# Block sets in the last stage of graph attention: seven sets of eight in place of two halves and the whole

### Which function is being tuned?

```python
h = jnp.maximum(_layernorm(x), 0.0)
# gat_conv, with a self loop for every node:
logits = leaky(a_src[src] + a_dst[dst] + a_edge)
ex = jnp.exp(logits - segment_max(logits, dst)[dst])
alpha = ex / segment_sum(ex, dst)[dst]
out = segment_sum(alpha[:, :, None] * xs[src], dst).reshape(N, 3 * 64) + gat_bias
# the chain at the end
y = layer_norm(h + (out @ w1 + b1)) * ln1_g + ln1_b
y = layer_norm((y @ w2 + b2) + y) * ln2_g + ln2_b
x = x + y
h = jnp.maximum(_layernorm(x), 0.0)
# the next layer multiplies h three times by a matrix of edge counts
```

### What was edited?

Every loop over `HALVES` in the stage becomes one over `SETS`, seven sets of which six have eight blocks and the last has one. The operations behind the second product, which took all 49 blocks at once, go through the same seven sets. The exponentials, the roots on ScalarE and the semaphores are counted per set.

```diff
-            for (lo, hi), sem in zip(HALVES, gathered):
+            for (lo, hi), sem in zip(SETS, gathered):
                 for b in range(lo, hi):
                     pool.indirect_dma_start(sums[:, b, :], ...).then_inc(sem, 16)
...
-            root(nc, act, t, var, std, 3)
-            root(nc, act, t, var, std, 4)
+            for turn in range(1, 3):
+                for g, (lo, hi) in enumerate(SETS):
+                    root(nc, act, t.some(lo, hi), var, std, turn * len(SETS) + g + 1)
...
-            for g, (lo, hi) in enumerate(HALVES):      # combination of the softmax parts, and the first norm
+            for g, (lo, hi) in enumerate(SETS):
...
-            link(nc.vector.tensor_tensor(z[:, :, :], z[:, :, :], y[:, :, :], ALU.add))
-            layer_norm(nc, link, dve, y[:, :, :], z[:, :, :], t, var, std, 3)
-            link(nc.vector.tensor_tensor(y[:, :, :], y[:, :, :], wide(4), ALU.mult))
-            link(nc.vector.tensor_tensor(y[:, :, :], y[:, :, :], wide(5), ALU.add))
-            link(nc.vector.tensor_tensor(m.x[:, :, :], m.x[:, :, :], y[:, :, :], ALU.add))
-            layer_norm(nc, link, dve, m.h[:, :, :], m.x[:, :, :], t, var, std, 4)
-            link(nc.vector.tensor_scalar(m.h[:, :, :], m.h[:, :, :], 0.0, None, ALU.max))
+            for g, (lo, hi) in enumerate(SETS):
+                of = lambda v: v[:, lo:hi, :]
+                link(nc.vector.tensor_tensor(of(z), of(z), of(y), ALU.add))
+                layer_norm(nc, link, dve, of(y), of(z), t.some(lo, hi), var, std, len(SETS) + g + 1)
+                link(nc.vector.tensor_tensor(of(y), of(y), wide(4, hi - lo), ALU.mult))
+                link(nc.vector.tensor_tensor(of(y), of(y), wide(5, hi - lo), ALU.add))
+                link(nc.vector.tensor_tensor(of(m.x), of(m.x), of(y), ALU.add))
+            for g, (lo, hi) in enumerate(SETS):
+                of = lambda v: v[:, lo:hi, :]
+                layer_norm(nc, link, dve, of(m.h), of(m.x), t.some(lo, hi), var, std, 2 * len(SETS) + g + 1)
+                link(nc.vector.tensor_scalar(of(m.h), of(m.h), 0.0, None, ALU.max))
             counts(110, GATES)
```

More of the change, by code:

```diff
@@ L1015, in phase_gat_out @@
         ps_y = s.ps("ps_y", [P, 2, 512])
-        gathered = [s.sem(f"gathered{g}") for g in range(len(HALVES))]
+        gathered = [s.sem(f"gathered{g}") for g in range(len(SETS))]
         loaded, padded, folded, fold_taken = (s.sem(n) for n in ("loaded", "padded", "folded", "fold_taken"))
@@ L1023, in phase_gat_out @@
         sums_h = sums[:, :, 0:HEADS * D].rearrange("p b (h w) -> p b h w", h=HEADS)
-        starts = {lo: g + 1 for g, (lo, hi) in enumerate(HALVES)}
+        starts = {lo: g + 1 for g, (lo, hi) in enumerate(SETS)}
         block = ctx.enter_context(nc.Block())
@@ L1106, in _ @@
                 nc.scalar.copy(right[:, b % 2, :], ps_r[:, b % 2, 0:P]).then_inc(block_taken, 1)
-            for g, (lo, hi) in enumerate(HALVES):
+            for g, (lo, hi) in enumerate(SETS):
                 root(nc, act, t.some(lo, hi), var, std, g + 1)
```

### Where does the old version spend its time?

How to read it: one execution, slowest core, us unless ns; L and a number is a source line. 1 busy time by engine, 2 the same in 40 slices (tenths; PEclk the granted TensorE clock), 3 DMA queues, 4 the chain that set the end, 5 groups by cost and what they waited for, 6 DMA issues and landing times. The chain is left out here.

```text
span 8237.1 us, 83800 instructions
## 1 busy us (share of the span) xinstructions
PE 4458.7 (54%) x22318; PEld 2844.4 (35%) x22318; DVE 4737.7 (58%) x8617; ACT 787.8 (10%) x2276; POOL 4949.0 (60%) x5013
## 2 busy tenths in 40 slices
PE   2166666666666666241001999734444444437999
PEld 2155454454444444230000544422222222222224
DVE  6699999999999999678800000123333333335554
ACT  1011111111111111010000000001111111100000
POOL 6777777777777777777775000177777777760000
PEclk9555555555555555555555999756666666658998
DMA  9633333333333333300002988433433334334332
GB/s 326 232 97 101 96 101 97 96 101 96 99 99 97 101 96 100 96 1 0 0 0 71 385 313 316 150 101 105 106 104 105 105 104 107 104 74 132 120 116 74
DMA packets 463688, 973.09 MB, mean 118 GB/s; under 512 B 161870, under 2 KB 246854, under 8 KB 443199
## 3 DMA queue, kind: packets, MB, share of 16 engines
q1 hardware_dynamic: 299184, 831.57, 28.0%
q0 software_dynamic: 160848, 118.47, 9.4%
q10 hardware_dynamic: 3496, 21.03, 0.8%
HBM read 597.56 MB, written 373.05 MB: 118 GB/s over the span
## 5 line engine op out<-in xcount | busy, mean ns | idle before, releaser
L125 POOL DMA_INDIRECT adj<-gr_value,gr_cell x1568 | 1556.9, 993 | 491.8 <-issue 481.0
L754 POOL DMA_INDIRECT ga_rows<-table,all_src x1568 | 1532.5, 977 | 491.6 <-issue 470.0
L1258 POOL DMA_INDIRECT em_rows<-table,em_index x1568 | 1479.3, 943 | 486.7 <-issue 456.3
L120 DVE TENSOR_SCALAR_CACHE_REDUCE gr_same<-gr_key,gr_query 128x784 bf16<-128x784 f32 (+31 forms) x1568 | 1186.1, 822 | 1.7 <-issue 1.3
L1343 PE MATMUL li_acc<-li_adj,li_parts 128*64 128x512 f16 (+1 forms) x5733 | 674.7, 372 | 783.0 <-DMA li_adj<-adj 761.5
L1694 DVE TENSOR_TENSOR_SCAN em_run<-em_flags,em_run,em_ps_m 128x512 f32<-128x512 bf16 x196 | 250.9, 1280 | 1336.3 <-PE em_ps_m L1675 1336.3
L1242 PE MATMUL ga_ps_r<-all_ident,ga_scaled 128*128 128x128 f32 x2352 | 582.9, 419 | 763.0 <-DVE ga_run L932 763.0
L1242 PE MATMUL em_ps_r<-all_ident,em_rows 128*128 128x128 f32 x784 | 218.6, 434 | 1116.9 <-DMA em_rows<-table,em_index 1116.9
L932 DVE TENSOR_TENSOR_SCAN ga_run<-ga_keep,ga_entry,ga_ps_r 128x512 f32<-128x512 bf16 x588 | 729.7, 1271 | 70.5 <-DVE ga_entry_d L927 38.1
L1242 PEld LDWEIGHTS ga_ps_r<-all_ident,ga_scaled 128*128 128x128 f32 x2352 | 473.1, 223 | 852.1 <-issue 835.8
L1242 PE MATMUL ga_ps_b<-all_ident,ga_run 128*128 128x128 f32 x2352 | 584.3, 398 | 300.9 <-ACT ga_back L817 300.9
(11 more groups left out here) (351 smaller groups left out, 6367.8 us busy)
## 6 DMA issues: line engine op xcount, KB each, us to landing
li_adj<-adj SPq DMA_DIRECT2D x147, 1632.0 KB, 8.9
sums_heads<-ga_back SPq DMA_DIRECT2D x196, 800.0 KB, 3.6
adj<-gr_zero SPq DMA_DIRECT2D x102, 784.0 KB, 4.7
filled<-gr_zero SPq DMA_DIRECT2D x196, 256.0 KB
em_fill<-filled SPq DMA_DIRECT2D x196, 256.0 KB, 3.5
em_flags<-flags SPq DMA_DIRECT2D x392, 128.0 KB, 3.5
sums<-em_back SPq DMA_DIRECT2D x196, 256.0 KB, 2.1
dt_adj<-adj SPq DMA_DIRECT2D x49, 896.0 KB, 4.7
```

Source lines behind the costliest of these rows:

```text
L120: return nc.vector.tensor_scalar(self.same[:, slot, 0:upto], self.key[:, run, 0:upto], self.query[:, run, at], 0.0, ALU.is_equal, ALU.add, ...
L125: return pool.indirect_dma_start(d["adj"], bass.IndirectOffsetOnAxis(self.cell[:, run, e:e + 1], 0), self.value[:, run, e:e + 1], None)
L754: pool.indirect_dma_start(rows[:, b, u * TW:(u + 1) * TW], None, d["table0"], bass.IndirectOffsetOnAxis(m.src[:, c * U + u:c * U + u + 1], ...
L1258: pool.indirect_dma_start(rows[:, b, slot(u) * D:(slot(u) + 1) * D], None, table, bass.IndirectOffsetOnAxis(index[:, b, u:u + 1], 0)).then ...
```

### How fast was the old version?

| what | value |
|---|---|
| median of three runs (lowest, highest) | 8215.89 us (8214.93, 8238.06) |
| the profiled execution: time, span | 8238.96 us, 8237.1 us |
| POOL, gathers of the stage (first start, end) | 3425.0 to 3495.5 us |
| POOL, last write into `adj` starts | 4475.6 us |
| DVE busy over the span | 4737.7 us (58%) |
| POOL busy over the span | 4949.0 us (60%) |

### What was predicted before the run?

POOL was taken to bound the stage, its writes and gathers losing 63 us beside DVE's operations; about 22 us would remain, so 41 us go, giving 8175 us, range 8157 to 8200.

### Faster or slower?

New time over old: 0.9945, so faster.

The kernel with seven sets takes 8183.02 us (median of five, 8180.63 to 8209.53). The kernel before, in the runs on the same chip, takes 8238.06 us (8214.93 to 8243.73). The ratio is 0.9945, 95% interval 0.9927 to 0.9963: faster by over 0.3%.

What follows compares the result with a forecast made beforehand.

Steps and rivals of the forecast that it cites:

- VectorE's own time isn't on the path: In this stage, 60 to 100 us more of DVE are taken by the slack and the lead of the counts.
- gets in at the second boundary: With sets of eight, a POOL write gets in 1.46 us on, losing 0.20 us in place of 0.5 to 2.2.
- The strongest way to slower: POOL misses boundaries between short linked operations, 2.9 us per write; 47 writes lose 78 us, 8231 us; slower had chance 0.02.
- The sum: POOL's loss to DVE in the stage falls from 63 to about 22 us, so 41 us go: 8175 us.
- the first term: POOL's loss before the change: 54 us in 736 writes and about 9 us in 49 gathers, together 63 us.
- the remaining 22 us: POOL's loss after the change: 93 writes lose 19 us, partial waits add a few, about 22 us.
- all 186 operations as one row: The chain's 31 operations per set, 186 in all, take 136 us, with 93 writes losing 19 us.

Runs made afterwards that it cites:

- halves everywhere: The kernel before the change, with halves of 24 and 25 blocks also behind the second product; 8230.39 us, ratio to the kernel before 0.9981.

### Why was the prediction right, and one term of it wrong?

The prediction said 8175 us, from 8157 to 8200; measured were 8183.02 us.

**The main cause.** GpSimd sets the end of this stage with 736 indirect writes, and an issue that begins while VectorE runs a TENSOR_TENSOR with both inputs in SBUF waits for its end. The change cut these from up to 3.43 us to 0.69 us, and what they cost GpSimd fell from 53.4 to 20.5 us; the stretch from its first gather to its last write fell by 32.6 us, and the kernel by 33 us, where executions that ran alike in the last stage are compared (8214.93 and 8215.89 us before, 8180.63 to 8183.17 us after). That it is this kind of operation and not VectorE's load is shown by two kernels: twelve more reductions of 3.42 us ahead of the last part, 41 us of VectorE, left the stretch at 1017.7 us (1018.0 without), and twelve more products of 3.43 us in the same place made it 1043.9 us. That both inputs must be in SBUF is seen in the traces: 23 writes that began during a TENSOR_TENSOR with one input in PSUM took 0.95 to 0.96 us, as undisturbed.

**VectorE's own time isn't on the path.** The prediction allowed 60 to 100 us more of it; 59 us came, in 366 more instructions, its last count ended some 80 us later, and GpSimd still wrote for some 280 us behind it. Right.

**A write gets in at the end of an operation, wants in again 1.26 us later, and gets in at the second boundary, 1.46 us on.** Measured 1.45 us. Other sizes show that this step is the mechanism and not a fit. In the softmax part, rows of 15 operations without a break, the loss goes up and down with the block count: 19.2 us with 24 and 25 blocks (1.79 us apart), 1.7 us with 17 and 16 (1.26 to 1.32 us), 22.2 us with twelve (1.98 us, the second boundary), 7.6 us with eight (1.45 us, the second), 6.7 us with four (1.38 us, the third).

**The strongest way to slower** was that GpSimd misses boundaries between short operations. In rows of TENSOR_TENSOR it missed none, not even with operations of 0.42 us. The boundary it did pass has another operation behind it, the ReLU's TENSOR_SCALAR: in the kernel before one write took 4.94 us there, about 1.1 us more than its wait for the TENSOR_TENSOR alone.

**The sum: 63 us lost would become 22, so 41 us go.** The step that was off is the first term. Counting everything above 1.26 us per write as lost to VectorE, the prediction took in six pauses of GpSimd, 8 us together, which stand in every kernel, five of the six in the kernel before at a time when VectorE only counts or does nothing. It left them out of the time after. With them on both sides the same sum is 55 to 22 us, 33 us saved and 8183 us, and measured were 53.4 to 20.5 us. The mechanism and the remaining 22 us held; the pauses are the 8 us by which the forecast lies too low.

**What the change owes to which part.** With only the last part, which took all 49 blocks at once, cut into halves the stretch was 1041.3 us, 9.3 us less than before; from there to sets of eight everywhere are 23.3 us, of which 18.5 us lie in the softmax part and the first norm. Where the prediction treated all 186 operations as one row, the norms are different: a reduction doesn't hold GpSimd, so the next write falls anywhere into the operation behind it. At 0.20 us for every second operation the 90 of the softmax part would lose 9.0 us and the 96 of the norms 9.6 us; measured were 7.6 and 12.9 us. That the sum came out at 22 us is in part luck: too much in one part and too little in the other nearly cancelled. They did not in my forecasts for halves in the whole stage (1030 us forecast, 1041.3 measured) and for sets of twelve (1040 and 1035.0).

The Trainium skill, "SBUF — State Buffer", section "Who interferes with whom", says that a VectorE instruction with two SBUF inputs contends with a GpSimd instruction that reads SBUF, and that tensor_reduce never contends on trn2. These traces agree: 3.15 us beside the product, 0.96 us beside the reduction. The same section infers that tensor_tensor doesn't hold up descriptor generation, since that needs the write side of the port. For these indirect transfers, whose indices lie in SBUF, the measurement decides otherwise: tensor_tensor does hold them up, until the running operation ends. The section "SBUF: two separate sides" of the same page has whichever of the two starts first hold the pair for its whole instruction; here VectorE's next operation began 0.03 us after the last and kept its 0.69 us while GpSimd, let in between them, worked on for another 0.8 us.

### What carries over to other kernels?

Where GpSimd's indirect transfers bound a stage, VectorE's two-input operations on SBUF beside them lengthen it though VectorE itself has time to spare: look at the duration of the issues under each kind of operation before moving or slicing work, and keep such operations short, or as long as GpSimd's own period. In unbroken rows don't expect shorter to be better; work out at which boundary the next issue comes in, and pick the size by that. When a loss is read as "all above the undisturbed period", look first for pauses that have another cause, since they stay.

### What did the runs show of the hardware?

**GpSimd pauses at every 112th issue.** The gap before that write is 1.7 us in place of 0.3 (1.1 to 1.2 us in four cases). In all eight traces the count from one pause to the next is 112 issues, whether 142.8 us lie between them or, where VectorE's operations hold the writes up, as many as 179 us. In the timeline of the kernel before, with VectorE idle:

```profile
4111.69 0.96 POOL L125 DMA_INDIRECT adj<-gr_value,gr_cell  x1 [1.74 <-issue]
4112.95 0.96 POOL L125 DMA_INDIRECT adj<-gr_value,gr_cell  x1 [0.30 <-issue]
```

No run here shows why.

**A write waits for its turn and then runs beside the next operation.** It ends 0.82 us behind the end of the operation that held it, whether that took 1.29, 1.76 or 3.43 us, and VectorE's cadence doesn't change. In the eight traces 466 gathers and writes began during a TENSOR_TENSOR with both inputs in SBUF (at least 0.1 us behind its start and 0.25 us before its end); 463 of them end 0.81 to 0.88 us behind it. The 23 that so began during one with an input in PSUM didn't wait; in the kernel after (x2 is two operations in a row):

```profile
3766.88 1.28 DVE L1183 TENSOR_TENSOR go_z<-go_ps_y,go_vec 128x512 f32<-128x512 f32 x2
3767.00 0.96 POOL L125 DMA_INDIRECT adj<-gr_value,gr_cell  x1 [0.30 <-DVE gr_same L120]
```

**The ReLU's TENSOR_SCALAR, with one input in SBUF, holds a write too.** In the kernel after, three writes that began during its 0.43 us took 1.02 us and ended 0.83 us behind it. The other three of the 466 had a longer one of 0.96 to 1.79 us behind the operation that held them, and ended 0.12 us behind the TENSOR_SCALAR. In the kernel before:

```profile
3817.69 3.42 DVE L238 TENSOR_TENSOR all_h<-all_h,go_stat 128x3136 f32<-128x3136 f32 x1
3818.12 4.94 POOL L125 DMA_INDIRECT adj<-gr_value,gr_cell  x1 [0.30 <-issue]
3821.15 1.79 DVE L1205 TENSOR_SCALAR all_h<-all_h 128x3136 f32<-128x3136 f32 x1
```

With the ReLU in halves two writes take 2.19 and 2.03 us there. No kernel varied this operation alone.

**The two groups of times come from the clock in the last stage.** The windows of the last matmuls, before and then after:

```profile
8163.00:8205.00 42.00, 41.65 (x196) 41.62 (x196) 6.40 (x10) 0.27 (x1) 0.00 (x0) 0.50 0.00 0
8205.00:8228.00 23.00, 21.36 (x101) 21.18 (x100) 4.58 (x8) 0.00 (x0) 0.00 (x0) 0.50 0.02 4
```

```profile
8137.00:8159.00 22.00, 21.65 (x195) 21.63 (x194) 6.04 (x9) 0.27 (x1) 0.00 (x0) 1.00 0.00 1
8159.00:8171.00 12.00, 11.41 (x103) 11.28 (x101) 4.92 (x8) 0.00 (x0) 0.00 (x0) 1.00 0.00 1
```

The same 128 matmuls take 421 ns each at a granted clock of 0.50 (1.2 GHz) and 275 ns at 1.00 (2.4 GHz), and the tail from the first of them to the first store of the output takes 63 us or 33 us. In both profiles TensorE had been busy at 1.00 just ahead of it, for 61.2 of 63 us before and 35.2 of 37 us after. The profile with halves everywhere has 275 ns too, the other experiments 421 ns at the median, and either kernel has executions of both groups, so it goes with the execution rather than with the sets. From the start of the last write into `adj` to the end of the span it is 3761.5 us before, 3732.2 us after, 3730.1 us with halves everywhere and 3758.2 to 3761.5 us in the other five. So of the 55.9 us between the two profiled spans, 8237.1 and 8181.2 us, 32.6 us are the stretch and 29.3 us this; the first gather starts 6.0 us later in the execution after, which takes that much back. Nothing here shows what decides the clock, nor whether the change alters how often either group comes.
